# Forward DFT steps spread over the row tiles, and FFN results taken out of PSUM by ScalarE

### Which function is being tuned?

```python
xn = layernorm(x)
# attention: q, k, v projections, a 3-tap causal convolution on q and k,
# a long convolution of k*v with ssm_kernel by FFT, gated by q
kv = k * v
y = irfft(rfft(kv, n=2*Lq) * rfft(ssm_kernel, n=2*Lq), n=2*Lq)[..., :Lq]
y = (y + kv * D_skip) * q
attn = y @ Wo.T + bo
# ffn: 2048 -> 8192 -> 2048, hidden values rounded to a step of 0.1 and clipped to 16 bits
h = xn @ W1.T
qh = clip(round(h / 0.1), -32768, 32767)
ffn = gelu(qh * 0.1) @ W2.T
out = x + attn + ffn
```

### What was edited?

1. Forward products (`forward` on TensorE, `x_out` on ScalarE) no longer stand as 20 ahead of the first step and as 3, 3 and 4 behind the three q tiles of a step. Twelve stand ahead, and a step has them in groups of 3 behind its last FFN tile and 2, 2, 3 behind its q tiles (the first step has 18). They rotate through three PSUM banks, and the inverse products through two.
2. The FFN row tile is taken out of PSUM by ScalarE, times ten (`ten_times`); VectorE then works in SBUF in two passes: clip at both sides, then add the rounding constant. Before, VectorE read PSUM (times ten, upper clip), then made one pass in SBUF (lower clip, rounding constant).
3. The order of work of ScalarE and VectorE within a step is new: `gelu` comes one tile later than its tile, and `multiply` and `combine` of the first half stand ahead of the first FFN tile. `pr1` is twice as large, so the products of a group wait less for the inverse ones before.
4. Loads: the DFT table waits for 16 normalized tiles, the inverse table comes 8 weight units later, and the reloads of the first 32 FFN rows are spread over the third stage.

```diff
         def step_tiles(s):
             tiles = [("F", 2 * s, 0), ("F", 2 * s, 1), ("F", 2 * s + 1, 0), ("F", 2 * s + 1, 1)]
-            nx = [0, 0, 0, 0]
+            nx = [3, 3, 2, 3] if s == 0 else [0, 0, 0, 3]
             if s + 1 < 16:
                 tiles += [("Q", s + 1, x) for x in range(3)]
-                nx += [3, 3, 4] if s + 2 < 16 else [0, 0, 0]
-            return list(zip(tiles, nx))
+                nx += [2, 2, 3]
+            return list(zip(tiles, nx if s + 2 < 16 else [0] * 7))
...
# loads
+            E.wait_ge(s_nrm, 16)
             E.dma_start(out=fwdk[:, :], in_=d_fwd[:, :]).then_inc(s_tab, 16)
...
-            for i in range(UB, UB + 4):
-                unit(i)
-            E.wait_ge(s_win, 16)
-            E.dma_start(out=invt[:, :], in_=d_inv[:, :]).then_inc(s_invt, 16)
-            for i in range(UB + 4, len(units)):
+            for i in range(UB, len(units)):
+                if i == UB + 12:
+                    E.wait_ge(s_win, 16)
+                    E.dma_start(out=invt[:, :], in_=d_inv[:, :]).then_inc(s_invt, 16)
                 unit(i)
...
             for r in range(ROWS_B):
+                E.wait_ge(s_fmm, 2 * ROWS_B + r)
                 E.dma_start(out=arow[r][:, :], in_=a_sp[r]).then_inc(s_ald, 16)
...
# TensorE, forward
-                if m >= 2:
-                    E.wait_ge(s_xev, m - 1)
+                if m >= 3:
+                    E.wait_ge(s_xev, m - 2)
...
-                    mm = E.matmul(bank(3 + m % 2), table(t), rhs,
+                    mm = E.matmul(bank(3 + m % 3), table(t), rhs,
...
# TensorE, inverse
-                if n >= 3:
-                    E.wait_ge(s_y2, n - 2)
+                if n >= 2:
+                    E.wait_ge(s_y2, n - 1)
...
-                    mm = E.matmul(bank(5 + n % 3), part[:, o:o + 128],
+                    mm = E.matmul(bank(6 + n % 2), part[:, o:o + 128],
...
# ScalarE
+            def ten_times(r, tj):
+                n = ftile[(r, tj)]
+                E.wait_ge(s_fmm, n + 1)
+                if n >= 2:
+                    E.wait_ge(s_gelu, n - 1)
+                E.activation(ub[n % 2][:, :], row_bank(("F", r, tj)), AF.Copy, scale=10.0
+                             ).then_inc(s_fq, 1)
...
             for s in range(16):
-                m = 10 * (s + 2)
-                gelu(2 * s, 0)
-                gelu(2 * s, 1)
-                for (kind, r, x), nx in step_tiles(s)[4:]:
-                    q_out(r, x)
+                due = {1: [(2 * s, 0)], 2: [(2 * s, 1)], 3: [(2 * s + 1, 0)], 4: [(2 * s + 1, 1)]}
+                for i, ((kind, r, x), nx) in enumerate(step_tiles(s)):
+                    if kind == "Q":
+                        q_out(r, x)
+                    else:
+                        ten_times(r, x)
                     for _ in range(nx):
                         x_out(m)
                         m += 1
-                    if x == 0:
-                        gelu(2 * s + 1, 0)
+                    for t in due.get(i, []):
+                        gelu(*t)
...
# VectorE
             def ffn_tile(r, tj):
                 n = ftile[(r, tj)]
                 u = ub[n % 2]
-                E.wait_ge(s_fmm, n + 1)
-                if n >= 2:
-                    E.wait_ge(s_gelu, n - 1)
-                E.tensor_scalar(u[:, :], row_bank(("F", r, tj)), 10.0, 32767.0, OP.mult, OP.min
-                                ).then_inc(s_fq, 1)
                 E.wait_ge(s_fq, n + 1)
-                E.tensor_scalar(u[:, :], u[:, :], -32768.0, MAGIC, OP.max, OP.add
-                                ).then_inc(s_fz, 1)
+                E.tensor_scalar(u[:, :], u[:, :], 32767.0, -32768.0, OP.min, OP.max
+                                ).then_inc(s_fm, 1)
+                E.wait_ge(s_fm, n + 1)
+                E.tensor_scalar(u[:, :], u[:, :], MAGIC, None, OP.add).then_inc(s_fz, 1)
...
             for s in range(16):
                 iv = inv_step(s)
                 multiply(s, 0)
+                combine(s, 0)
+                ffn_tile(2 * s, 0)
                 q_tile(s)
-                ffn_tile(2 * s, 0)
                 if iv:
                     y2(*iv, 0)
-                combine(s, 0)
                 ffn_tile(2 * s, 1)
+                multiply(s, 1)
                 if iv:
                     y2(*iv, 1)
-                multiply(s, 1)
                 ffn_tile(2 * s + 1, 0)
                 if iv:
                     y2(*iv, 2)
+                ffn_tile(2 * s + 1, 1)
                 combine(s, 1)
-                ffn_tile(2 * s + 1, 1)
                 if iv:
                     y2(*iv, 3)
```

More of the change, by code:

```diff
@@ L234, in build_nc @@
         pr = alloc(SB, "pr", 2 * 4 * 2 * GS)
-        pr1 = alloc(SB, "pr1", 2 * GS)
+        pr1 = alloc(SB, "pr1", 2 * 2 * GS)
         SB.close()
@@ L239, in prod_part @@
         def prod_part(g, m, c):
-            if m == 1 and c == 0 and g % 2 == 1:
-                return pr1[:, :]
+            if c == 0 and g % 2 == 1:
+                return pr1[:, 2 * m * GS:2 * (m + 1) * GS]
             return pr[:, (8 * m + 2 * c) * GS:(8 * m + 2 * c + 2) * GS]
@@ L316, in build_nc @@
         s_bq = sem("s_bq")
-        s_fmm, s_fq, s_fz, s_gelu = sem("s_fmm"), sem("s_fq"), sem("s_fz"), sem("s_gelu")
+        s_fmm, s_fq, s_fm, s_fz, s_gelu = (
+            sem("s_fmm"), sem("s_fq"), sem("s_fm"), sem("s_fz"), sem("s_gelu"))
         s_ast = [sem("s_ast0"), sem("s_ast1")]
@@ L709, in _ @@
             E.wait_ge(s_kev, 160)
-            for i in range(4):
+            for i in range(3):
                 forward(i)
[L712 to L720, removed]
+            m = 3
+            for x in range(3):
+                row_tile(("Q", 0, x))
+                for _ in range(3):
+                    forward(m)
+                    m += 1
             for s in range(16):
-                m = 10 * (s + 2)
                 for i, (t, nx) in enumerate(step_tiles(s)):
@@ L872, in x_out @@
                 E.wait_ge(s_xmm, m + 1)
-                E.copy(xc[s % 2][:, i * GS:(i + 1) * GS], bank(3 + m % 2)).then_inc(s_xev, 1)
+                E.copy(xc[s % 2][:, i * GS:(i + 1) * GS], bank(3 + m % 3)).then_inc(s_xev, 1)
+            def ten_times(r, tj):
[5 more added lines that the diff above has]
+                             ).then_inc(s_fq, 1)
             def gelu(r, tj):
@@ L889, in gelu @@
                     E.dma_start(out=a_sp[r], in_=ast[r % 2][:, :]).then_inc(s_ast[r % 2], 16)
-            for i in range(4):
+            for i in range(3):
                 x_out(i)
[L893 to L901, removed]
-            for s in range(16):
-                m = 10 * (s + 2)
-                gelu(2 * s, 0)
-                gelu(2 * s, 1)
-                for (kind, r, x), nx in step_tiles(s)[4:]:
-                    q_out(r, x)
+            m = 3
+            for x in range(3):
+                q_out(0, x)
+                for _ in range(3):
+                    x_out(m)
+                    m += 1
+            for s in range(16):
+                due = {1: [(2 * s, 0)], 2: [(2 * s, 1)], 3: [(2 * s + 1, 0)], 4: [(2 * s + 1, 1)]}
[4 more added lines that the diff above has]
+                        ten_times(r, x)
                     for _ in range(nx):
@@ L910, in _ @@
                         m += 1
-                    if x == 0:
-                        gelu(2 * s + 1, 0)
+                    for t in due.get(i, []):
+                        gelu(*t)
                 if s == 15:
-                    gelu(2 * s + 1, 0)
-                gelu(2 * s + 1, 1)
+                    gelu(2 * s + 1, 1)
             for kind, r in cjobs:
-                gelu(r, 0)
-                gelu(r, 1)
+                for x in range(2):
+                    ten_times(r, x)
+                    if x == 1:
+                        gelu(r, 0)
+                    elif r > ROWS_B:
+                        gelu(r - 1, 1)
+            gelu(FC - 1, 1)
         @blk.vector
@@ L1125, in combine @@
                 E.wait_ge(s_td, n + 1)
[L1126 to L1129, removed]
+                if g > 0 and c == 1:
+                    E.wait_ge(s_imm, 8 * (g - 1) + 4 * (m + 1))
                 elif n == 1:
@@ L1139, in y2 @@
                 E.wait_ge(s_q, 4 * g + h + 1)
-                E.tensor_mul(q, bank(5 + n % 3), q).then_inc(s_y2, 1)
+                E.tensor_mul(q, bank(6 + n % 2), q).then_inc(s_y2, 1)
             for s in range(16):
```

### What did one profiled run look like?

One profiled execution on the slowest core, in us unless ns is written; L12 is line 12 of the kernel. 1 busy time (PEld: TensorE's weight loads), 2 busy tenths in 40 slices (PEclk: granted clock), 3 DMA queues, 4 the chain that ended last, 5 costly groups with the idle time before them and its releaser, 6 DMA issues.

```text
span 2203.8 us, 27692 instructions; the slowest of 8 cores (2161.7 to 2203.8 us)
## 1 busy us (share of the span) xinstructions
PE 2023.6 (92%) x10048; PEld 977.1 (44%) x10048; DVE 896.8 (41%) x1073; ACT 548.4 (25%) x951; POOL 216.5 (10%) x411
## 2 busy tenths in 40 slices
PE   4899999999999997888878878999999999899898
PEld 3544455555555543343434434444444344344343
DVE  6745344533353355757757677323300100100101
ACT  5842333333322233333333333111100000000000
POOL 1000000000000000110100001111111111111110
PEclk9978899999999999999999999999999999999999
DMA  9725555464426629966678545575564654645643
GB/s 258 246 55 110 121 107 114 107 124 111 115 55 105 90 69 133 182 116 138 120 143 153 90 116 83 108 174 77 77 124 77 118 93 77 143 77 77 139 76 96
DMA packets 195618, 253.09 MB, mean 115 GB/s; under 512 B 99104, under 2 KB 117664, under 8 KB 189984
## 3 DMA queue, kind: packets, MB, share of 16 engines
q0 software_dynamic: 58160, 110.69, 35.1%
q1 hardware_dynamic: 132720, 132.25, 21.8%
q10 hardware_dynamic: 4608, 8.39, 1.3%
HBM read 284.33 MB, written 56.62 MB: 155 GB/s over the span
## 4 chain that ended last, share of the span: by engine, by line
PE 84%; DMA 6%; ACT 4%; DVE 3%; issue 2%; POOL 0%; SPq 0%; DVEq 0%; ACTq 0%; POOLq 0%
PE ps L605 31%; PE ps L760 23%; PE ps L663 22%; PE ps L703 3%; DMA sb_ringa<-wv 2%; DMA sb_own<-x_slab 2%; PE ps L627 2%; PE ps L688 2%; DMA sb_ring<-wq 1%; ACT sb_aja L857 1%; ACT sb_aja L865 1%; ACT sb_xc L873 1%; PE ps L591 1%; DMA sb_ring<-w 1%; DMA sb_ring<-w2o 0%
## 5 line engine op out<-in xcount | busy, mean ns | idle before, releaser
L663 PE MATMUL ps<-sb_own,sb_ring 128*128 128x512 bf16 (+1 forms) x2816 | 584.2, 366 | 22.7 <-DVE sb_ub L1083 9.6
L663 PEld LDWEIGHTS ps<-sb_own,sb_ring 128*128 128x128 bf16 x2816 | 276.0, 99 | 320.7 <-issue 35.5
L1178 DVE TENSOR_TENSOR sb_own<-ps,sb_own 128x512 f32<-128x512 f32 x32 | 22.1, 692 | 513.2 <-PE ps L760 506.6
L760 PE MATMUL ps<-sb_own,sb_a 128*128 128x512 bf16 x1024 | 223.6, 379 | 0.0
L760 PE MATMUL ps<-sb_ring,sb_a 128*128 128x512 bf16 x1024 | 223.6, 379 | 0.0
L1083 DVE TENSOR_SCALAR sb_ub<-ps 128x512 f32<-128x512 f32 x128 | 88.2, 689 | 204.6 <-PE ps L663 204.6
L760 PEld LDWEIGHTS ps<-sb_ring,sb_a 128*128 128x128 bf16 x1024 | 100.3, 98 | 120.8
L760 PEld LDWEIGHTS ps<-sb_own,sb_a 128*128 128x128 bf16 x1024 | 100.1, 98 | 120.9
L688 PE MATMUL ps<-sb_kvw,sb_fwdk 128*128 128x512 bf16 x240 | 70.6, 385 | 84.5 <-ACT sb_xc L873 82.5
L802 ACT ACTIVATE sb_vv<-ps,sb_bvg 128x512 bf16<-128x512 f32 (+2 forms) x112 | 70.2, 627 | 246.9 <-PE ps L605 246.9
L605 PE MATMUL ps<-sb_low,sb_ring 128*128 128x512 bf16 (+2 forms) x640 | 130.8, 349 | 0.8 <-DVE sb_high L377 0.5
(11 more groups left out here) (105 smaller groups left out, 2223.4 us busy)
## 6 DMA issues: line engine op xcount, KB each, us to landing
sb_ring<-w POOLq DMA_DIRECT2D x128, 256.0 KB, 4.6
kvw_sp<-sb_wout SPq DMA_DIRECT2D x16, 1280.0 KB, 5.9
sb_ring<-w2o POOLq DMA_DIRECT2D x80, 256.0 KB, 4.5
sb_own<-w2o POOLq DMA_DIRECT2D x80, 256.0 KB, 4.4
khat_sp<-sb_kvw SPq DMA_DIRECT2D x144, 128.0 KB, 2.5
sb_kh<-khat_sp SPq DMA_DIRECT2D x16, 1024.0 KB, 6.7
sb_xt<-x_slab SPq DMA_DIRECT2D x15, 1024.0 KB, 12.0
sb_kvw<-x_slab SPq DMA_DIRECT2D x10, 1024.0 KB, 13.1
```

Source lines behind the costliest of these rows:

```text
L663: mm = E.matmul(row_bank(t)[:, :e - s], unit_tile(u + h // 8)[:, (h % 8) * 128:(h % 8 + 1) * 128], own3[:, h, s:e], start=(h == 0), stop=( ...
L760: mm = E.matmul(bank(tc), lhs, unit_tile(us[x // 2])[:, (x % 2) * 512:(x % 2 + 1) * 512], start=(ch == 0), stop=(ch == 79))
```

### What were the times without the change?

| | |
|---|---|
| median of 3 runs | 2186.45 us (2180.06 to 2255.58) |
| the profiled execution | 2205.3 us; span of its slowest core 2203.8 us |
| spans of the 8 cores in it | 2161.7 to 2203.8 us |
| granted TensorE clock of the 8 cores | 0.968 to 0.985 |
| TensorE busy (slowest core) | 2023.6 us, 92% |
| VectorE busy | 896.8 us, 41% |
| ScalarE busy | 548.4 us, 25% |

### Did it help?

Change in run time: -4.3%.

The changed kernel took 2087.65 us (median of 4 runs, 2082.9 to 2092.58) against 2183.72 us before: ratio 0.9566, 95% interval 0.9532 to 0.9599, so 96 us less. Where one of a kernel's runs was slow, as one of the four before was (2255.58 us), the ratio leaves it out and the median does not; by the ratio the gain is 95 us. The profiled execution had spans of 2056.4 to 2081.4 us on the 8 cores.

The account below looks back on a forecast made before the run. TensorE was taken to set the pace in the second stage, its largest wait being for copies to xc. The sum was 2186 - 70 - 8 + 8, about 2116 us, with a range of 2092 to 2150 us.

Parts of the forecast that it names:

- The forward products wait 82.5 us, and about 70 of them go.: Second stage, TensorE: of 82.5 us in 49 waits for ScalarE's copies to xc, about 70 us would go.
- The 9.6 us of row tiles waiting for VectorE mostly go.: Second stage: the 9.6 us that row tiles wait for VectorE would mostly go, entered as 8 us in the sum.
- Some 8 us come back, as weights and transposed loads have less slack in a shorter stage.: Second stage, loads: weights and transposed loads would have less slack, with DMA engines already full, costing some 8 us.
- TensorE's own work stays the same.: Second stage: TensorE's own work would not change, so the sum has no term for it.
- The strongest way to the other side: Second stage: ScalarE waits in a gelu for nearly full VectorE; about 50 us of waits return, some 2166 us; no separate chance.
- a base of 2186 us: Whole kernel: the time before the change from which the prediction's sum starts, 2186 us.

### Why was the prediction right in direction and too small?

The main cause of the measured gain of 96 us is that TensorE hardly waits any more for ScalarE's copies of the forward products: 82.6 us in 49 waits before, 14.9 us in 12 after (core 1). The products now come in groups of two or three behind the row tiles, and nearly every group finds its three PSUM banks free. With that part of the change alone, VectorE evicting as before, the kernel took 2093.1 us against 2183.5 us (ratio 0.9574), and with the whole change 2087.65 us (0.9566). ScalarE's eviction of the FFN tiles alone gave 2177.2 us, 6 us less; inside the whole change its share can't be told from zero.

The prediction was 2116 us, with 2092 us as the lower end of its range; 2087.65 us lies 4 us below. Its steps are judged on core 1, whose traces have all matmul records.

- *The forward products wait 82.5 us, and about 70 of them go.* Right: 82.6 us became 14.9 us, 67.7 us less.
- *The 9.6 us of row tiles waiting for VectorE mostly go.* Right: 9.8 us became nothing. Both halves of the change touch this wait: it is gone with ScalarE's eviction alone, and 5.4 us remain with the new places alone.
- *Some 8 us come back, as weights and transposed loads have less slack in a shorter stage.* Mis-sized: row tiles waited 10.3 us for weights before and 9.8 us after, so nothing came back on balance.
- *TensorE's own work stays the same.* This is the step that failed. Its instructions are the same, but their time is not: between the first forward product and the first output product the same matmuls were busy for 688.4 us before and 669.1 us after. These 19.3 us were not in the sum, because every wait was priced at the idle time that the table of waits gives it.
- *The strongest way to the other side: ScalarE, in order, stands in a gelu for VectorE, and copies come late.* It happens once, for 9.1 us, and not as a steady state (see the last section); VectorE, nearly full in that forecast, was busy for 441 of 696 us.

The idle time fell by 77.9 us where the sum had 70, and with 19.3 us of shorter busy time the stretch lost 97.2 us. The 7.9 us more of idle time and the 19.3 us are 27 of the 28 us between forecast and measurement; smaller terms of either sign (a base of 2186 us for 2183.7, 4.6 us more in the rest of the program, another slowest core) nearly cancel.

What a wait costs beyond its idle time shows when one bank is taken away from the changed kernel and nothing else: on core 1 idle time grew by 18.0 us and the stretch by 27.9 us. Two things are in the other 9.9 us. First, the modelled end of a run of matmuls lies about 0.16 us behind the point at which a following matmul could start (six forward matmuls last 1.46 us to their modelled end, and the next tile starts 1.30 us after they began), so the profile counts each wait some 0.16 us too short. Second, the granted clock was lower behind some chains of such waits. The timeline of TensorE in the kernel before, core 1:

```profile
965.99 0.38 PE L688 MATMUL ps<-sb_kvw,sb_fwdk 128*128 128x512 bf16 x1 [3.23 <-ACT sb_xc L873]
...
970.92 0.38 PE L688 MATMUL ps<-sb_kvw,sb_fwdk 128*128 128x512 bf16 x1 [1.79 <-ACT sb_xc L873]
972.34 2.48 PE L663 MATMUL ps<-sb_own,sb_ring 128*128 128x342 bf16 x16 [1.05 <-DVE sb_ub L1083]
...
977.05 0.86 PE L688 MATMUL ps<-sb_kvw,sb_fwdk 128*128 128x512 bf16 x2 [1.79 <-ACT sb_xc L873]
977.77 5.30 PE L663 MATMUL ps<-sb_own,sb_ring 128*128 128x512 bf16 x16
...
984.64 3.62 PE L663 MATMUL ps<-sb_own,sb_ring 128*128 128x512 bf16 x16
```

and the stretch at its end (busy us of PE, PEld, DVE, ACT and POOL, then the granted clock, the DMA share and GB/s):

```profile
977.00:984.00 7.00, 6.84 (x24) 2.71 (x25) 2.71 (x4) 2.00 (x4) 0.00 (x0) 0.76 0.88 161
```

After waits of 3.2, 1.8, 1.1 and 1.8 us within 15 us, an FFN tile of 16 matmuls takes 5.30 us where the next takes 3.62 us. The clock granted from 977 to 984 us is 0.76 on average, so TensorE spent part of that time at the lower of its two levels, 1.2 GHz, and the rest at 2.4 GHz. Before, the clock of core 1 was 0.97 or 0.98 in each of the five stretches of 100 us from 900 to 1400 us; after the change it was 1.00 in all five.

The records of the matmuls and of the clock in the two traces of core 1 separate the two. Gaps in TensorE's work between the first forward and the first output product fell from 73 to 26; 47 x 0.16 us are 7.5 us. TensorE was busy at the lower level for 30.4 us before and for 8.0 us after; at half the speed that cost it 15.2 and 4.0 us, 11.2 us less. Together 18.7 of the 19.3 us. (Up to 900 us the clock went the other way, 0.97 before and 0.92 after, but that cost little: more than half of the time at the lower level after the change fell into waits.) With the one bank taken away the gaps rise from 26 to 60, which is 5.4 us, and the time lost to the clock from 4.0 to 6.8 us: 8.2 of the 9.9 us.

The Trainium skill, "TensorE: Matmul & The Clock Gate", section "A second HAM failure mode: psum-queue depth-cycling", tells of a kernel whose TensorE cycles through PSUM banks and idles briefly between groups of matmuls, so that its clock swings between the two levels and throughput is lost. The trace agrees: 0.97 to 0.98 with 49 bank waits, 1.00 once nearly all of them are gone.

### What carries over to other kernels?

Price a TensorE wait by more than its idle time: here a stretch gave back 97.2 us when 78 us of idle time went, as each wait also hid 0.16 us and some were followed by a lower clock. Ask of each group of products how many PSUM banks it finds free and what stands ahead of its copies on the evicting engine, and set the size of the group and the number of banks together: of the 96 us, smaller groups with two banks gave 54 us and a third bank with the old groups 67 us, each with the rest of the change in place. Moving an eviction from a loaded engine to a less loaded one was worth here no more than TensorE had waited for it: 9.8 us of waits, and 6 us of time.

### What did the runs show that was not expected?

Most of the idle time that is left lies in the first 112 us of the stage (112.2 - 91.3 = 20.9 of 26.7 us on core 1, up to 900 us), and its longest wait comes from a load. The timeline of core 1 after the change, all engines:

```profile
874.28 2.29 DVE L1114 TENSOR_TENSOR sb_ta<-sb_xc,sb_kh 128x4096 bf16<-128x4096 bf16 x1 [21.41 <-DMA sb_kh<-khat_sp]
...
884.38 0.63 ACT L892 ACTIVATE sb_ast<-sb_ub 128x512 bf16<-128x512 int16 x1 [11.43 <-DVE sb_ub L1094]
...
888.62 2.29 DVE L1117 TENSOR_TENSOR sb_tb<-sb_xc,sb_kh 128x4096 bf16<-128x4096 bf16 x1
...
891.05 1.56 ACT L872 CAST sb_xc<-ps 128x512 bf16<-128x512 f32 x3 [2.67 <-DVE sb_tb L1117]
...
891.78 1.44 PE L691 MATMUL ps<-sb_kvw,sb_fwdk 128*128 128x512 bf16 x3 [9.05 <-ACT sb_xc L872]
```

VectorE waited 21.4 us for the spectrum `kh`, and ScalarE 11.4 us in a gelu for VectorE. Its copies of forward products, behind the gelu in its order, then waited once more, until VectorE's late multiply had read the `xc` that they write over, and TensorE stood for 9.05 us. Thus the longest of the 12 waits that the table puts down to the copies begins with a load, while the DMA engines were full (share 1.22 from 860 to 880 us). With the new places alone, without ScalarE's eviction and the new loads and orders, this wait was 3.1 us, but a row tile waited up to 10.3 us for weights, and the stretch was as long.
